# A vision tower layer: h stored by two DMAs a chunk, with its columns in another order

**Trace summary.** How to read it: one execution, slowest core, us unless ns; L and a number is a source line. 1 busy time by engine, 2 the same in 40 slices (tenths; PEclk the granted TensorE clock), 3 DMA queues, 4 the chain that set the end, 5 groups by cost and what they waited for, 6 DMA issues and landing times.

```text
span 1456.7 us, 39837 instructions
## 1 busy us (share of the span) xinstructions
PE 1278.0 (88%) x15492; PEld 857.0 (59%) x15492; DVE 1026.5 (70%) x1740; ACT 718.3 (49%) x2795; POOL 213.6 (15%) x436
## 2 busy tenths in 40 slices
PE   2587428899999999999999999999999999999975
PEld 2465426666666666666666666666666666666632
DVE  7898576676767777777777777777777777777642
ACT  3353365553545555555555555555555555555510
POOL 1687100111111111111111111001111000111000
PEclk9999769999999999999999999999999999999987
DMA  5389441454555555555655555555555455565431
GB/s 200 89 217 264 124 130 31 93 105 81 110 110 109 111 109 111 109 110 109 110 110 110 104 105 109 103 97 104 107 107 104 101 99 107 110 110 95 81 80 51
DMA packets 339131, 161.25 MB, mean 111 GB/s; under 512 B 303504, under 2 KB 322064, under 8 KB 338976
## 3 DMA queue, kind: packets, MB, share of 16 engines
q1 hardware_dynamic: 338976, 158.84, 52.5%
HBM read 49.75 MB, written 33.55 MB: 57 GB/s over the span
## 4 chain that ended last, share of the span: by engine, by line
PE 32%; DVE 22%; SPq 12%; DMA 12%; ACT 12%; issue 8%; POOL 1%; DVEq 0%; ACTq 0%; POOLq 0%
PE ps L537 17%; PE ps L524 13%; DMA arena<-arena 11%; ACT arena L783 8%; DVE arena L1136 5%; SPq L416 4%; SPq L393 3%; SPq L346 2%; DVE arena L1048 2%; DVE arena L1170 2%; SPq L367 2%; DVE arena L1145 1%; PE ps L472 1%; DVE arena L1164 1%; DVE stage L1188 1%
## 5 line engine op out<-in xcount | busy, mean ns | idle before, releaser
L783 ACT ACTIVATE arena<-arena 128x64 f32<-128x64 f32 x1024 | 339.8, 333 | 37.6 <-DVE arena L1145 37.6
L537 PE MATMUL ps<-arena,wqkv_s 128*128 128x128 f16 x6144 | 357.3, 220 | 0.1
L537 PEld LDWEIGHTS ps<-arena,wqkv_s 128*128 128x128 f16 x6144 | 351.3, 99 | 0.9 <-issue 0.3
L524 PE MATMUL ps<-wo_s,arena 128*128 128x512 f16 x1536 | 336.7, 379 | 1.8 <-DVE arena L1048 1.8
L524 PEld LDWEIGHTS ps<-wo_s,arena 128*128 128x128 f16 x1536 | 150.2, 98 | 183.1 <-issue 2.1
L524 PE MATMUL ps<-wb_s,arena 128*128 128x512 f16 x768 | 176.6, 388 | 32.0 <-DMA arena<-arena 32.0
L854 POOL TENSOR_SCALAR arena<-arena 128x1 f32<-128x1 f32 x64 | 37.3, 583 | 1109.5 <-DVE arena L1222 899.5
L783 ACT ACTIVATION_READ_ACCUMULATOR arena<-arena 128x1 f32 x1024 | 191.4, 187 | 0.0
L717 ACT ACTIVATE arena<-ps 128x512 f16<-128x512 f32 x128 | 76.4, 597 | 212.9 <-PE ps L537 187.7
L524 PE MATMUL ps<-wa_s,arena 128*128 128x512 f16 x768 | 179.8, 385 | 0.0
L1048 DVE TENSOR_TENSOR arena<-ps,arena 128x512 f16<-128x512 f32 x128 | 85.2, 686 | 116.3 <-ACT arena L717 116.3
(11 more groups left out here) (152 smaller groups left out, 1385.0 us busy)
## 6 DMA issues: line engine op xcount, KB each, us to landing
arena<-h_rows SPq DMA_DIRECT2D x64, 512.0 KB, 4.4
h_rows<-arena SPq DMA_DIRECT2D x64, 256.0 KB, 4.3
out_rows<-arena SPq DMA_DIRECT2D x32, 512.0 KB, 3.5
stage<-in_L_attn_Wqkv SPq DMA_DIRECT2D x1, 4352.0 KB, 13.8
stage<-in_L_attn_Wo SPq DMA_DIRECT2D x8, 512.0 KB, 5.7
arena<-in_x SPq DMA_DIRECT2D x16, 128.0 KB, 4.5
wb_s<-in_L_ffn_A_w SPq DMA_DIRECT2D x1, 2048.0 KB, 19.3
stage<-in_L_ffn_B_w SPq DMA_DIRECT2D x1, 2048.0 KB, 8.5
```

The source lines that it names most:

```text
L524: mm = pe.matmul(dst, xt[:, s, k, :], w[:, ws, k, cols], start=(k == 0 and n == 0), stop=(k == ktiles - 1 and n == 2))
L537: mm = pe.matmul(bank[BANK_OF[user]][:, (m % 4) * P:(m % 4 + 1) * P], wqkv_s[:, ws, k, m * P:(m + 1) * P], x1T[:, s, k, :], start=(k == 0 ...
L783: ins = act.activation(v, v, ACT.Exp, bias=nmax[:, h:h + 1], accum_out=ssum[:, h:h + 1])
```

**Timings so far.**

- median of 3 executions: 1455.93 us (1452.51 to 1461.55)
- the profiled execution, its time and its span: 1458.52 us, 1456.7 us
- the first load of h from DRAM is issued at: 155.99 us
- 98 to 137 us (39 us): VectorE, TensorE, GpSimd busy: 34.29, 31.24, 33.61 us
- 98 to 137 us: share of the DMA engines, rate: 0.95, 263 GB/s
- 45 to 98 us: share of the DMA engines, rate: 0.63, 156 GB/s

**Task.**

```python
A = exp(A_abslog + 1j * A_phase)                  # 64 rows (h) x 64 modes (n)
Cc = (x[..., 0] + 1j * x[..., 1]) * (A - 1) / log(A)   # c, h, n
K = exp(log(A)[:, :, None] * arange(1024))        # h, n, l
h = 2 * einsum("chn,hnl->chl", Cc, K).real        # 64 x 64 x 1024
h = h + attention(layernorm(h))                   # 32 heads, with Wqkv and Wo
h = h + ffn(layernorm(h))                         # 64 experts of rank 8, top 16
```

**Modification.** The factor for q is written with its four columns in the order 0, 2, 1, 3. A partition of a result then holds q = 2 l and 2 l + 1, with l the half of the partitions, so 512 neighbouring columns of h (2 KB) in place of two pieces of 256 (1 KB) that lie 512 columns apart. A chunk is stored by two DMAs of 512 KB, where it was four of 256 KB. In SyncE's program the store of chunk n-1 now comes ahead of the load of x for chunk n+2. The table's four products go to four temporaries, and the sum and the difference are written in the new order.

```diff
--- before.py
+++ after.py
@@ -301,7 +301,7 @@
 
             eng.wait_ge(krow_ready, SEQ)
             for b in range(2):
-                eng.wait_ge(k_stored[b], 64 * CHUNKS // 2)
+                eng.wait_ge(k_stored[b], 32 * CHUNKS // 2)
 
         def apart(eng):
 
@@ -335,26 +335,25 @@
                 wait(sp, xT_ready, n + 1)
                 load_x(n + 2, b)
 
-            k_v = h_dram.rearrange("(c h) (qh ql r) -> ql c h qh r", h=SEQ, ql=2, r=RW_)
+            k_v = h_dram.rearrange("(c h) (l w) -> l c h w", h=SEQ, l=2)
 
             def store_k(n, b):
 
                 wait(sp, krow_ready, HC * (n + 1))
-                src = krow[b].rearrange("p (h q r) -> p h q r", h=HC, q=2)
-                for ql in range(2):
-                    for qh in range(2):
-                        sp.dma_start(k_v[ql, :, bass.ds(n * HC, HC), qh, :],
-                                     src[ql * BATCH:(ql + 1) * BATCH, :, qh, :]).then_inc(k_stored[b], 16)
+                src = krow[b].rearrange("p (h w) -> p h w", h=HC)
+                for l in range(2):
+                    sp.dma_start(k_v[l, :, bass.ds(n * HC, HC), :],
+                                 src[l * BATCH:(l + 1) * BATCH, :, :]).then_inc(k_stored[b], 16)
 
             next_x(0, 0)
             for n in range(1, 6):
+                store_k(n - 1, (n - 1) % 2)
                 next_x(n, n % 2)
-                store_k(n - 1, (n - 1) % 2)
             with sp.Fori(3, 3 + KT // 2) as j:
                 for b in range(2):
                     n = 2 * j + b
+                    store_k(n - 1, 1 - b)
                     next_x(n, b)
-                    store_k(n - 1, 1 - b)
                     wait(sp, wqkv_lo, n - 5)
                     sp.dma_start(stage[:, bass.ds((n - 6) * HID, HID)],
                                  wo[bass.ds((n - 6) * P, P), :]).then_inc(wo_in, 16)
@@ -676,7 +675,7 @@
             def chunk(n, j, b):
 
                 if not isinstance(j, int) or j > 0:
-                    act.wait_ge(k_stored[b], 64 * j)
+                    act.wait_ge(k_stored[b], 32 * j)
                 for u in range(HC):
                     wait(act, k_ready, HC * n + u + 1)
                     act.activation(krow[b][:, u * HALF:(u + 1) * HALF], k_bank[u % 2], cp).then_inc(krow_ready, 1)
@@ -968,13 +967,15 @@
             dve.wait_ge(g_ready, 2)
             s1, s2 = (vtab[v][:, :, Q_COLS] for v in range(2))
             grb, gib = (g4[:, k, :].unsqueeze(2).broadcast_to([P, SEQ, NQ]) for k in (7, 8))
-            tmp = [turn[:, :, v * NQ:(v + 1) * NQ] for v in range(2)]
-            dve.tensor_tensor(gtab[0], s1, grb, ALU.mult)
-            dve.tensor_tensor(tmp[0], s2, gib, ALU.mult)
-            dve.tensor_tensor(gtab[1], s2, grb, ALU.mult)
-            link(dve.tensor_tensor(tmp[1], s1, gib, ALU.mult))
-            dve.tensor_tensor(gtab[0], gtab[0], tmp[0], ALU.add).then_inc(tabs_ready, 1)
-            dve.tensor_tensor(gtab[1], gtab[1], tmp[1], ALU.subtract).then_inc(tabs_ready, 1)
+            tmp = [turn[:, :, v * NQ:(v + 1) * NQ] for v in range(4)]
+            dve.tensor_tensor(tmp[0], s1, grb, ALU.mult)
+            dve.tensor_tensor(tmp[1], s2, gib, ALU.mult)
+            dve.tensor_tensor(tmp[2], s2, grb, ALU.mult)
+            link(dve.tensor_tensor(tmp[3], s1, gib, ALU.mult))
+            by_half = [t.rearrange("p h (l m) -> p h l m", l=2) for t in tmp]
+            g_cols = [g.rearrange("p h (m l) -> p h l m", m=2) for g in gtab]
+            dve.tensor_tensor(g_cols[0], by_half[0], by_half[1], ALU.add).then_inc(tabs_ready, 1)
+            dve.tensor_tensor(g_cols[1], by_half[2], by_half[3], ALU.subtract).then_inc(tabs_ready, 1)
             dve.wait_ge(tabs_ready, 2)
 
             def chunk(n, b):
```

**Predicted.** SyncE's queue was taken as the limit in making h, with DMA 95% busy and VectorE close behind. About 4 us from the last chunks, 1.94 and 1.5 at the end gave 7, less 1 for x: 1450 us, range 1444 to 1458.

**Effect.** Slower: a run takes 1.3% more time than it did.

The kernel became slower: 1476.78 us (median of 4, 1473.43 to 1479.16) against 1456.92 us (median of 4, 1452.51 to 1461.55), a ratio of 1.0131 with a 95% interval of 1.0100 to 1.0161. The profiled execution took 1479.16 us, its span 1477.3 us.

What follows compares the result with a forecast made beforehand.

Steps and rivals of the forecast that it cites:

- two issues fewer for a chunk: SyncE's queue, making of h: two of four store issues go, about 1.9 us of a chunk.
- The term for x: Load of x behind a store, making of h: lands 4.9 us after its issue, 1 us taken off the gain.
- the strongest way to the other side: x for chunk n+2 waits until chunk n-1 is evacuated: about 13 us for two chunks, 1459 us in the end.
- The gain that was counted on: Making of h: 4 us in four last chunks, 1.94 us ScalarE idle and about 1.5 us last store; sum 7 us.
- no gap left: SyncE's queue, steady chunk of 6.3 us: 3.75 us issuing four stores, the rest filled by loads of Wo and x.
- the next limit: VectorE, making of h: products 4.9 us a chunk, with the split of Wqkv 1.4 more, together 6.3 us.
- those chunks: The eight chunks that also split Wqkv: VectorE needs 6.3 us there, so they gain next to nothing.
- the last chunks: Four last chunks of the making of h: about 1 us each can be won, 4 us.

**Why the prediction was wrong.**

The forecast was a gain: 1450 us in a range of 1444 to 1458, with 0.03 for slower by over 1%. Measured were 1476.78 us, 1.3% slower. The kernel was said to be limited by SyncE's queue, two issues fewer for a chunk were to be worth about 7 us in all, and the later load of x was to cost 1 us.

The main cause is the order in SyncE's queue. The load of x stands behind the 1 MB store of a chunk, and TensorE needs that x before its next contraction but one. With the old order put back alone and the two larger stores kept, the kernel took 1409.77 us where the kernel before took 1410.93 and the changed one 1429.09 (all three with copies for transposes in the second stage). With the new order alone in the kernel before it took 1429.58. The order is the whole loss of 18 to 20 us.

- **The term for x was mis-sized: 1 us was taken off, 20 were lost.** The route was named, as the strongest way to the other side (evacuation, issues, landing and the next contraction, "about 13 us for two chunks", 1459 us in the end), and it was not believed. Measured were 15.47 us for two chunks. x took 5.65 to 5.74 us to land, not 4.9, a turn of x of 1.60 to 1.97 us had been left out, and the contraction took 4.93 to 5.76 us, not the 3.81 of a row read at the full clock.
- **The landing time of a load was read behind something smaller.** x landed 4.9 us after its issue in the kernel before, mostly 0.2 to 0.4 us behind the DMA ahead of it in the queue, there 512 KB of Wo, and that was carried to a place behind 1 MB of store. The store took 6.9 to 7.3 us from its first issue to its last landing, with two issues and with four alike, and x landed right behind it. Put between the wait for the chunk and the stores, it landed 4.5 us after its issue, the wait of TensorE was gone, and the kernel (with the same copies) took 1406.72 us. Where a load stands in its queue was what counted, not how many issues stand ahead of it. The Trainium skill, "DMA: Bandwidth & Descriptors", section "Queues, rings and completion order", says that on each DMA engine descriptors are consumed in ring order, that a later one may still finish its write before an earlier one, and that the semaphore increment, by which a load counts as landed, lands only after every earlier write from that engine. The traces agree: in every chunk x landed behind what stood ahead of it in the queue, by 0.2 us at the least.
- **The clock was not in the sum.** TensorE waited some 3 us for x once in two chunks, and behind such waits the granted clock was 0.50 to 0.74 (1.2 GHz for all or part of the stretch); a contraction rose from 3.82 to as much as 6.1 us. Over the whole making of h TensorE was busy for 84.82 us before and 100.14 after, with the same 738 instructions. With those waits filled by matmuls on the identity, x as late as ever, the time fell from 1429.09 to 1423.15 us and the first load of h from 174.67 to 170.19. So some 4 to 6 of the 18 us were the clock and 12 to 14 the wait. The Trainium skill, "TensorE: Matmul & The Clock Gate", section "HAM oscillation — how this bites in real kernels", describes this: a loop whose matmuls wait for a load each time falls back to the lower clock each time; the trace agrees (0.50 right behind one wait, 1.00 in the chunk after it).
- **The gain that was counted on came in part, and not from SyncE's issue time.** SyncE was said to have no gap left, though its issues filled 5.0 of the 6.3 us of a chunk, and two of the four issues were to save about 1.9 us of it. The stores' issues did fall from 3.75 to 1.43 us, but the issues behind them grew, that of x from 0.74 to 1.70 and of Wo from 0.55 to 1.87, so SyncE's sum for a chunk stayed at 5.0 us; with the order put back it is 4.96 (1.43 + 1.64 + 1.89). Still, with the order put back the larger runs moved 291 GB/s from 98 to 140 us where the kernel before moved 263, and over the seven chunks around it a chunk went from 6.43 to 5.90 us, 3.7 us together; what shortened it is not isolated. VectorE was busy for 39.97 of those 42 us, so the next limit was as near as the prediction said. Of the 3.7 us, 2.1 are left at the first load of h and 1.2 in the total, within what the runs scatter.
- **Right:** VectorE and SyncE as the two near limits: VectorE goes from one split of Wqkv to the next in 5.86 us (6.3 in the forecast), before and with the order put back alike, so those chunks gained nothing on it, as forecast; and the last chunks, without the split, went from 6.5 to 5.4 us, about the 1 us each that was forecast. Right too, that nothing behind the first load of h changes (1300.7 and 1300.2 us). The larger stores alone are harmless.

Open is why a load's issue behind a store of two 512 KB DMAs mostly takes 1.6 to 2.2 us; no run isolates it. Not tried was a third buffer for x, or x on another queue.

**What to carry to other kernels.**

In one queue a small load that an engine waits for goes ahead of a large store that is needed later: here the same load and the same stores in another order cost 18 to 20 us. Before a load is moved back, go round the ring that it closes (who frees its buffer, what stands ahead of it, who waits for it), with the bytes ahead of it counted and with the matmuls at the clock that they have behind a wait. When fewer issues are to relieve a queue, look at how long the remaining ones take, not at their number.

**What the runs showed of the hardware that was not expected.**

- Where something stood ahead of it in SyncE's queue, a load of x landed right behind that, in nearly every chunk 0.2 to 0.6 us later. The 1 MB store took about 7 us from its first issue to its last landing (6.9 to 7.3), whether x was issued 1.69 or 3.84 us after that first issue.
- The time of an issue on SyncE's queue is not constant for a kind of DMA. The load of x took up to 2.16 us to issue right behind two stores of 512 KB, and mostly 0.56 us where it stands between the wait and the stores and the last issue ended 1.3 to 2.7 us before. The place ahead of its own chunk's stores is not enough: in the same kernel an x that came 0.4 us after the end of an issue of Wo took 1.60 us. The timeline of SyncE's queue in the kernel with x between wait and stores has both kinds side by side, x at L325 ahead of the stores of its chunk, Wo at L362 behind them:

```profile
115.22 0.56 SPq L325 DMA_DIRECT2D arena<-in_x  x1
...
115.99 1.43 SPq L345 DMA_DIRECT2D h_rows<-arena  x2
...
117.79 1.66 SPq L362 DMA_DIRECT2D stage<-in_L_attn_Wo  x1
```

- Work without use can pay: 2.84 us of matmuls on the identity in each of six waits brought the first load of h 4.5 us forward and the total down by 5.9 us, with the granted clock at 0.97 in place of 0.87 from 98 to 140 us.
